# Third layer of a four-layer Perceiver kernel: head pairs by fours in row and column groups, sums by ones, turned bank scores with a norm from a Gram product

### Which function is being tuned?

```python
x = x + _L2_xattn_ref(_layernorm(x), ctx_1024, ctx_1024, mask, Wq, bq, Wk, bk, Wv, bv, Wo, bo)
x = x + _L2_attn_ref(_layernorm(x), k, v)

def _L2_xattn_ref(query, key, value, mask, ...):      # 16 heads of 16, 256 keys
    q, k, v = heads(query @ Wq.T + bq), heads(key @ Wk.T + bk), heads(value @ Wv.T + bv)
    scores = einsum('bhqd,bhkd->bhqk', q, k) / sqrt(16)
    scores = where(mask[:, None, None, :], -1e9, scores)
    ctx = einsum('bhqk,bhkd->bhqd', softmax(scores), v)
    return merge(ctx) @ Wo.T + bo

def _L2_attn_ref(q, k, v):                            # bank of 2048 rows
    scores = einsum('btd,nd->btn', q, k)
    norm = linalg.norm(scores, axis=-1, keepdims=True)
    gated = gelu(scores / norm * sqrt(2048))
    return einsum('btn,no->bto', gated, v)
```

### What was edited?

Four head pairs form a quad, one unit per tile and half of the heads. Its scores are eight products on four row groups into four banks, its mixes 32 products: 16 with the values of a pair (32 columns) as weights, into four column groups, and 16 with ones as weights, which give every head's sum in the same layout. The mixed output so comes out turned, and the transposes of the output and their copies go. Mask and minimum are one DVE instruction for each half of a unit; six score buffers and eight buffers of turned probabilities take the place of two each. The bank rows are turned once and multiplied to a Gram matrix; the squared norm of a token's scores is then its row of x times Gram, dotted with x. Each token is scaled by it ahead of the scores, which are made turned (bank rows by tokens, 512 tokens at a time), so that gelu gives what the mix takes and the transposes of the gated scores go. For the first four tiles this preparation stands inside the cross attention.

```diff
--- before.py
+++ after.py
+    QUADS, UNITS_E, CELLS = 2 * TILES, 8 * TILES, 16
...
+    KEYS_AT, VALUES_AT, PROJECT_AT = {0: 0, 6: 1}, {2: 0, 7: 1}, 3
+    TURN_AT, Z_AT, SCALED_AT = {41: 0, 44: 1}, {49: 0, 52: 1}, {57: 0, 60: 1}
...
+        def least(u):
+            if u % 8 == 0:
+                dve.wait_ge(S("l2x keymask"), u // 8 + 1)
+            dve.wait_ge(S("l2x scores"), u // 4 + 1)
+            if u >= 6:
+                dve.wait_ge(S("l2x probs turned"), u - 5)
+            for b in range(2):
+                cut = slice(b * KEYS, (b + 1) * KEYS)
+                nc.vector.tensor_tensor_reduce(SM2[u % 6][:, cut], bank(u % 4)[:, cut], KEYMASK[u // 8 % 2][:, b, :], -1.0, 3e38,
+                                               ALU.add, ALU.min, LEAST2[u % 6][:, b:b + 1]).then_inc(S("l2x least"), 1)
+
+        def divide(q):
+            t, blk = q // 2, q % 2
+            dve.wait_ge(S("l2x mixed"), q + 1)
+            c.do(nc.vector.reciprocal(RECS2E, bank(6)[:, 256:512]))
+            nc.vector.tensor_tensor(MIXED2.rearrange("p b s q -> p (b s q)"), bank(6)[:, 0:256], RECS2E, ALU.mult)\
+                .then_inc(S("l2x divided"), 1)
+            dve.wait_ge(S("l2x divided"), q + 1)
+            c.do(nc.vector.tensor_scalar(PART2, MIXED2[:, :, 0, :], HEAD_OF[:, 0:1], None, ALU.mult))
+            if t >= 2:
+                dve.wait_ge(S("l2x y"), t - 1)
+            nc.vector.scalar_tensor_tensor(OT2[t % 2][:, blk, :].rearrange("p (b q) -> p b q", q=SEQ), MIXED2[:, :, 1, :],
+                                           HEAD_OF[:, 1:2], PART2, ALU.mult, ALU.add).then_inc(S("l2x oT"), 1)
+
...
+        def squares(g, pair, ps):
+            dve.wait_ge(S("l2a z"), 2 * g + pair + 1)
+            for n in range(2):
+                t = 4 * g + 2 * pair + n
+                nc.vector.tensor_tensor_reduce(JUNK, ps[:, n * D:(n + 1) * D], XNE[:, t, :], 1.0, 0.0, ALU.mult, ALU.add,
+                                               SQUARES[:, t:t + 1]).then_inc(S("l2a squares"), 1)
+                dve.wait_ge(S("l2a squares"), 4 * g + 2 * pair + n + 1)
+
+        def scale(g):
+            in_turn(rstd_of(HALVES[g], c, 4, SQUARES[:, HALVES[g].cols], 0.0))
+            dve.wait_ge(S("l2a x turned"), DC * (g + 1))
+            for t in tiles_of(g):
+                nc.vector.tensor_scalar(XNE[:, t, :], XNE[:, t, :], AllTiles.rstd[:, t:t + 1], 2048.0 ** 0.5, ALU.mult, ALU.mult)\
+                    .then_inc(S("l2a scaled"), 1)
+
...
-            dve.wait_ge(S("l2a squares"), 4 * (t + 1))
-            c.do(nc.vector.tensor_reduce(LENGTH.one[0][:], SQUARES, AX, ALU.add))
-            in_turn(rstd_of(LENGTH, c, 1, LENGTH.one[0][:], 0.0))
-            if t:
-                dve.wait_ge(S("l2a gelu"), 4 * t)
-            nc.vector.tensor_scalar(LENGTH.one[4][:], LENGTH.rstd[:, 0:1], 2048.0 ** 0.5, None, ALU.mult)\
-                .then_inc(S("l2a norm"), 1)
-            if t:
-                add(t - 1, "l2a", SIDE[1][:, 0:D], None)
-            for q in (1, 3):
-                dve.wait_ge(S("l2a gelu turned"), 4 * t + q + 1)
-                nc.vector.tensor_copy(GATED_T[:, 512 * q:512 * (q + 1)], TURNS_E[(4 * t + q) % 3])\
-                    .then_inc(S("l2a gT by vector"), 1)
...
+        for v in range(UNITS_E + 3):
+            if v < UNITS_E:
+                least(v)
+            w = v - 3
+            t, r = w // 8, w % 8
+            if w < 0:
+                continue
+            if w >= 5 and w % 4 == 1:
+                divide((w - 5) // 4)
+            if t + 1 < TILES and r in VALUES_AT:
+                keep_values(t + 1, VALUES_AT[r], bank(7))
+            if t and r == PROJECT_AT:
+                residual(t - 1)
+                if t == 4:
...
-                nc.scalar.activation(GATED[:, 512 * q:512 * (q + 1)], bank(q), ACT.Square, accum_out=SQUARES[:, q:q + 1])\
-                    .then_inc(S("l2a squares"), 1)
-            act.wait_ge(S("l2a norm"), t + 1)
-            for q in range(4):
-                nc.scalar.activation(GATED[:, 512 * q:512 * (q + 1)], bank(q), ACT.Gelu, scale=LENGTH.one[4][:])\
-                    .then_inc(S("l2a gelu"), 1)
-            for q in (0, 2):
-                act.wait_ge(S("l2a gelu turned"), 4 * t + q + 1)
...
+        for n in range(2 * CELLS):
+            act.wait_ge(S("l2a scores"), n + 1)
+            if n < 4:
+                act.wait_ge(S("l2x mixed"), QUADS)
+            else:
+                act.wait_ge(S("l2a mixed"), n - 3)
+            nc.scalar.activation(GATED_T[n % 4], bank(n % 3), ACT.Gelu).then_inc(S("l2a gelu"), 1)
...
+        def bank_lengths(g, pair, at):
+            if pair == 0:
+                pe.wait_ge(S("l2a xnT"), DC * (g + 1))
+                pe.wait_ge(S("gram"), DC)
+            banks.wait(at)
+            for n in range(2):
+                t = 4 * g + 2 * pair + n
+                last = product(bank(at)[:, n * D:(n + 1) * D], lambda i: XNT_ALL[:, i, t * P:(t + 1) * P],
+                               lambda i: GRAM[:, i, :], DC)
+            last.then_inc(S("l2a z"), 1)
+            banks.until(at, S("l2a squares"), 4 * g + 2 * pair + 2)
+
+        def scores(q):
+            t, blk = q // 2, q % 2
+            pe.wait_ge(S("l2x queries"), 4 * t + 2 * blk + 2)
+            pe.wait_ge(S("l2x ks"), DC * t + blk + 1)
+            for b in range(2):
+                for n in range(4):
+                    if b == 0:
+                        banks.wait(n)
+                    at, rows = 8 * (2 * blk + b) + 2 * n, slice(32 * n, 32 * n + 32)
+                    last = nc.tensor.matmul(bank(n)[:, b * KEYS:(b + 1) * KEYS],
+                                            QUERIES_APART[t % 2][rows, at:at + 2, :].rearrange("p h t -> p (h t)"),
+                                            KT2[t % 2][rows, blk, b * KEYS:(b + 1) * KEYS], start=True, stop=True)
+            last.then_inc(S("l2x scores"), 1)
+            for n in range(4):
+                banks.until(n, S("l2x least"), 2 * (4 * q + n) + 2)
+
+        def turn(u):
+            pe.wait_ge(S("l2x probs"), 2 * u + 2)
+            banks.wait(4 + u % 2)
+            for i in range(4):
+                last = nc.tensor.transpose(bank(4 + u % 2)[:, i * P:(i + 1) * P], SM2[u % 6][:, i * P:(i + 1) * P], ident)
+            last.then_inc(S("l2x probs turned"), 1)
+            banks.until(4 + u % 2, S("l2x probsT"), u + 1)
+
+        def mix(q):
+            t, blk = q // 2, q % 2
+            pe.wait_ge(S("l2x probsT"), 4 * q + 4)
+            pe.wait_ge(S("l2x vs"), 2 * t + 2)
+            banks.wait(6)
+            for sums in range(2):
+                for b in range(2):
+                    for k in range(2):
+                        for n in range(4):
+                            pair = 4 * blk + n
+                            last = nc.tensor.matmul(bank(6)[32 * n:32 * n + 32, 256 * sums + P * b:256 * sums + P * (b + 1)],
+                                                    K["ones"][:, 0:32] if sums else
+                                                    VALUES[t % 2][:, 2 * b + k, 32 * pair:32 * pair + 32],
+                                                    PT2[(4 * q + n) % 8][:, (2 * b + k) * P:(2 * b + k + 1) * P],
+                                                    start=(k == 0), stop=(k == 1))
+            last.then_inc(S("l2x mixed"), 1)
+            banks.until(6, S("l2x divided"), q + 1)
+
...
+        for n in range(8):
+            banks.wait(n % 4)
+            for m in range(4):
+                last = nc.tensor.transpose(bank(n % 4)[:, m * P:(m + 1) * P],
+                                           E["l2a_k"][:, m % 2, (2 * n + m // 2) * P:(2 * n + m // 2 + 1) * P], ident)
+            last.then_inc(S("rows turned"), 1)
+            banks.until(n % 4, S("rows kept"), n + 1)
...
+            if g == 0:
+                pe.wait_ge(S("rows kept"), 8)
+                for i in range(DC):
+                    banks.wait(4 + i)
+                    product(bank(4 + i)[:, 0:D], lambda n: BANK_ROWS[:, n, i * P:(i + 1) * P], lambda n: BANK_ROWS[:, n, :],
+                            CELLS).then_inc(S("gram made"), 1)
+                    banks.until(4 + i, S("gram"), i + 1)
+        for w in range(UNITS_E):
+            t, r = w // 8, w % 8
+            turn(w)
+            if w % 4 == 1 and w // 4 + 1 < QUADS:
+                scores(w // 4 + 1)
+            if w >= 5 and w % 4 == 1:
+                mix((w - 5) // 4)
+            if t + 1 < TILES and r in KEYS_AT:
+                keys(t + 1, KEYS_AT[r], 7)
+            if t + 1 < TILES and r in VALUES_AT:
+                values(t + 1, VALUES_AT[r], 7)
+            if t and r == PROJECT_AT:
...
-        def turn_gated(t):
-            for q in range(4):
-                n = 4 * t + q
-                pe.wait_ge(S("l2a gelu"), n + 1)
-                if n >= 3:
-                    kept = [m for m in range(n - 2)]
-                    pe.wait_ge(S("l2a gT by scalar"), sum(m % 2 == 0 for m in kept))
```

(42 more changed lines are left out.)

### Where does the old version spend its time?

One profiled execution on the slowest core, in us unless ns is written; L12 is line 12 of the kernel. 1 busy time (PEld: TensorE's weight loads), 2 busy tenths in 40 slices (PEclk: granted clock), 3 DMA queues, 4 the chain that ended last, 5 costly groups with the idle time before them and its releaser, 6 DMA issues. The chain is left out here.

```text
span 1981.3 us, 23593 instructions
## 1 busy us (share of the span) xinstructions
PE 1486.6 (75%) x8677; PEld 1057.0 (53%) x8678; DVE 780.6 (39%) x2522; ACT 570.9 (29%) x1252; POOL 267.0 (13%) x272
## 2 busy tenths in 40 slices
PE   6999997339991886236999979954999937818993
PEld 3567765227771444122666656644887823416772
DVE  6752456721104547862455542240100035630102
ACT  2224763012110343241444434411222202202120
POOL 0002432030003142002122100002000032030003
PEclk9999999669995898657788869966999968858996
DMA  5120000543332300001000000005555412024342
GB/s 213 43 102 6 17 12 1 227 151 117 117 96 73 75 1 1 0 0 43 11 23 22 1 1 1 1 7 191 170 186 191 153 56 83 1 88 145 114 142 75
DMA packets 59651, 146.52 MB, mean 74 GB/s; under 512 B 16181, under 2 KB 40786, under 8 KB 50834
## 3 DMA queue, kind: packets, MB, share of 16 engines
q1 hardware_dynamic: 54930, 132.43, 19.6%
q0 software_dynamic: 4608, 12.59, 2.0%
HBM read 124.09 MB, written 20.89 MB: 73 GB/s over the span
## 5 line engine op out<-in xcount | busy, mean ns | idle before, releaser
L347 PE MATMUL PS<-work 128*128 128x256 f32 (+4 forms) x2248 | 520.2, 391 | 13.7 <-PEq L272 10.9
L347 PEld LDWEIGHTS PS<-work 128*128 128x128 f32 (+2 forms) x2248 | 407.4, 183 | 115.9 <-issue 27.1
L1553 ACT ACTIVATE work<-PS,work 128x256 f32<-128x256 f32 (+2 forms) x248 | 121.6, 490 | 374.9 <-PE PS L347 374.9
L347 PE MATMUL PS<-params,work 128*128 128x256 f32 (+1 forms) x616 | 152.6, 401 | 21.8 <-DVE X L1808 19.6
L347 PEld LDWEIGHTS PS<-params,work 128*128 128x128 f32 x616 | 116.1, 210 | 44.7 <-issue 24.5
L1571 DVE TENSOR_TENSOR work<-PS,work 128x256 f32<-128x256 f32 (+2 forms) x78 | 33.0, 423 | 255.0 <-PE PS L347 255.0
L1588 POOL DMA_INDIRECT work<-slots_out,work x48 | 45.5, 948 | 611.9 <-SPq L1584 426.5
L347 PE MATMUL PS<-XNT_all,params 128*128 128x512 f32 (+2 forms) x304 | 117.0, 540 | 8.8 <-DVE work L764 2.3
L1561 DVE COPY work<-PS 128x256 f32<-128x256 f32 (+2 forms) x56 | 22.3, 440 | 253.9 <-PE PS L1285 253.9
L1285 PE MATMUL PS<-constants,work 128*128 128x128 f32 x156 | 25.4, 286 | 103.7 <-DMA work<-slots_in 103.6
L1324 POOL DMA_INDIRECT slots_in<-XN_all,work x48 | 50.4, 1049 | 388.6 <-DVE work L1445 374.9
(11 more groups left out here) (368 smaller groups left out, 2216.3 us busy)
## 6 DMA issues: line engine op xcount, KB each, us to landing
work<-l2f_experts SPq DMA_DIRECT2D x28, 1024.0 KB, 5.2
work<-l0f_experts SPq DMA_DIRECT2D x14, 1024.0 KB, 5.3
work<-l3f_experts SPq DMA_DIRECT2D x14, 1024.0 KB, 5.2
slots_out<-work SPq DMA_DIRECT2D x68, 128.0 KB
work<-ctxT SPq DMA_DIRECT2D x16, 512.0 KB, 7.9
work<-slots_in SPq DMA_DIRECT2D x62, 128.0 KB, 2.2
params<-params_e SPq DMA_DIRECT2D x1, 4354.0 KB, 31.7
XN_all<-ctx SPq DMA_DIRECT2D x8, 512.0 KB, 3.5
```

The lines of the kernel that those rows point to most:

```text
L347: last = nc.tensor.matmul(out_, lhsT(i), rhs(i), start=(first and i == 0), stop=(last_ and i == n - 1))
L1553: nc.scalar.activation(HT[n % 2][:, j, :], PS[:, k % 4 * 512:k % 4 * 512 + size], ACT.Gelu, bias=B1[n % 2][:, j:j + 1]).then_inc(S("gelu"), 1)
```

### How fast was the old version?

| what | value |
|---|---|
| time, median of 3 runs | 1985.7 us |
| the profiled execution: its time, its span | 1983.16 us, 1981.3 us |
| TensorE (PE) busy over the span | 1486.6 us, 75% |
| first exp to the last copy of a turned output in the changed cross attention | 943.08 to about 1159 us |
| 40 us from 1040: PE, DVE, ACT busy, granted clock | 37.33, 22.67, 18.68 us, 0.88 |
| 40 us from 1200, bank attention: PE, DVE, ACT busy, clock | 40.00, 9.29, 16.38 us, 1.00 |
| 40 us from 1240: PE busy, clock | 40.00 us, 1.00 |
| 160 us from 1160: PE busy in all | 142.45 us |

### What happened to the run time?

Run time went down by 3.6%.

The kernel after takes 1912.9 us (median of 4 runs, 1910.51 to 1915.65), against 1983.65 us for the kernel before in the same rounds: a ratio of 0.9643, 95% interval 0.9622 to 0.9664.

The account below looks back on a forecast made before the run. TensorE was taken to bound both changed stages, so its work and waits count. Gains of 20 (bank attention) and 23 (cross attention) less 5 (setup) make 38, so 1948 us, range 1915 to 1972.

Parts of the forecast that it names:

- the cross attention: Second layer's cross attention, about 216 us before: scores, waits, mixes, output transposes and added bank preparation together gain about 23 us.
- kept products: Cross attention, products the change leaves alone: the transposes stay, and no term counts a gain in such products' own time.
- TensorE's waits for exp: Cross attention, 15.8 us of waits at the transposes: should mostly go with deeper buffers, taken as a gain of 12 us.
- The scores: Cross attention scores: 41.5 us with two row groups side by side, 27 with four, a gain of 14.
- the mixes: Cross attention mixes: 512 products, 128 columns wide instead of 17, 45 us with four groups; nothing gained on 46.4.
- The feared rival: Cross attention mixes: four column groups not side by side, 143 us instead of 46.4, time near 2045 us; slower given 0.06.
- The setup: Setup stage: added Gram products and 32 transposes, but no longer through a single bank; a loss of about 5 us.
- The products for the Gram matrix: Setup stage: 32 added products at 0.45 us each by the bank mixes' price, 14 us.
- The bank attention: Bank attention: about 143 us to about 122, a gain of 20, as gated-score transposes and norm waits go.
- DVE below TensorE: Cross attention: DVE pays 421 ns for each masked minimum, and wide reciprocals, but stays below TensorE.

### Why was the prediction right in direction and wrong in size?

**The main cause.** The kernel went from 1983.65 to 1912.9 us, and 47.5 of these 71 us fell in the cross attention (220.8 to 173.3 us), where the forecast had 23. Most of them came from TensorE being kept at its full clock, and fewer from the array work that was saved. Before, TensorE waited 1.33 us for exp once a tile, because DVE stood waiting for the next tile's values ahead of a maximum that was due, and for some 3 to 6 us behind that wait the granted clock was 0.50; the mean of the stage was 0.81. When DVE kept those values one unit later and nothing else was changed, the kernel before took 1952.6 us, 29 us less than the 1981.5 of the same rounds, its cross attention 193.6 us, and a middle tile 21.8 us instead of 25.5. So 27 of the 47.5 us can be had without saving any array work. The changed kernel's middle tile takes 21.95 us. The mean clock of its stage is 0.98.

An estimate from the traces agrees. TensorE's busy time in stretches of 2 us, each times its granted clock, adds up to 166 us at the full clock in the cross attention of the kernel before, to the same 166 with the one reorder, and to 145 in the changed kernel. Its busy time fell from 204.8 to 148.3 us; by this estimate 21 of these 56.5 us are saved array work and 36 are clock. Against them stand 9 us of added idle time.

The Trainium skill, page "TensorE: Matmul & The Clock Gate", section "What's actually happening", says that the clock has two levels, half and full, and that the lower is the default from which activity releases it. The trace agrees on the levels: 0.50 and 1.00 are those of the 2 us stretches, and the readings between them lie where it changes.

**The step that failed: prices taken at the clock of before, with the clock left as it was.** The forecast added up TensorE's work and waits, and let the transposes of probabilities, keys, values and output projections stand at the time they took before. These products fell from 129.9 to 102.1 us. All but about 1 us of that, for one output projection that moved into the next stage, is the same work. The forecast called TensorE the bound because it was busy 37 of 40 us; the granted clock of those 40 us was 0.88, so part of that busy time was half-clock time. That the total came within 2 us of the range is in part luck, since terms missed both ways: 27 us of kept products were put at nothing, scores and mixes gained 29 us and not 14, and the waits cost 9 us where 12 were to be saved.

**The waits: those for exp went as forecast, but others came, and the buffers did something else.** The forecast took 12 us off TensorE's waits for exp, for deeper buffers. These waits did fall, from 15.8 to 4.8 us. But TensorE now waits 10.5 us for DVE to empty the bank that keys, values and output projections share, and 6.6 us for the masked minimum, and its idle time in the stage rose from 16.0 to 25.0 us. The deeper buffers are not what took the waits for exp away, as with two score buffers instead of six they are 5.4 us. What the buffers do is let DVE run ahead: with two the changed kernel took 1966.8 us, and in the traced execution the stage took 223.3 us, DVE waited 108.8 us for a buffer, and TensorE idled 54.8 us at a clock of 0.91. So without them 54 of the 71 us go, in waits and in clock together, and a forecast of waits for exp alone missed the larger share.

**The array work: direction right, both terms too small, and in the middle tiles not seen in the time.** The scores went from 41.5 to 23.6 us (27 forecast), the mixes from 46.4 to 34.9 (45 forecast, from the first layer's price for two column groups and a guess for four). The first layer's 137 ns a product halves to 68 with four groups. The feared rival, that the four column groups do not run side by side, was tried by issuing the mixes one group after the other: 186 ns a product instead of 61, and 1976.2 us in a single run. The danger was real, but 63 us and not the 97 that the rival's price gave, and it would not have made the kernel slower than before. That price, 279 ns, was the mean of one record, and records overlap. The Trainium skill, page "TensorEngine Tiling (Array Packing)", section "Theoretical Speedup", gives up to four times for a dimension of 32; 186 to 61 ns is 3.0 times here. In the middle tiles the saved work turned into waits, most of them for DVE: TensorE is busy 18.9 of a tile's 21.95 us, and all of 21.8 us in the old kernel without its wait.

**First and last tile.** Between the old kernel without its wait (193.6 us in this stage) and the changed one (173.3) lie 20 us. Up to the output projection of the first tile they take 39.5 and 29.3 us, from there to that of the seventh tile 132.5 and 138.3 (the changed kernel prepares the first half of the bank attention in that piece), and from there to the first bank scores 21.6 and 5.7. In the old kernel without its wait the first piece ran at a mean clock of 0.78 and the last at 0.50, as the last tile has no next tile's keys and values to make. Five needless key products in those places, 9.5 us of work, lifted the last piece to 0.93 and cost no time. The changed kernel's clock reads 1.00 from 1048 to 1120 us, and it makes its last mixes and its last output projection only behind the first bank scores. How the 20 us divide between clock, order and saved array work was not taken apart by a run.

**The setup.** A loss of 5 us was forecast and 3.6 us were gained. The products for the Gram matrix took 14.0 us as forecast (14). The trace shows what can have given back more, though no run tested it: the setup's idle time fell from 20.0 to 6.3 us with several banks in use, its clock rose from 0.75 to 0.96, and the transposes of the bank rows lie in the wait for the context's DMA.

**The bank attention was right.** Forecast 143 to 122 us, a gain of 20; measured 138.4 to 120.4, a gain of 18.1. Scores and mixes kept their price (60.2 us for the mixes, 58 forecast), the transposes of the gated scores and the waits for the norm went, and TensorE is busy 118.8 of 120.4 us at a clock of 1.00.

**DVE below TensorE: true as a share, but not free.** DVE is busy 110.4 of 173.3 us in the changed cross attention, where the forecast saw half of its time free; sixteen reciprocals take 1757 ns each, 28.1 us in all. Yet TensorE waits 10.5 us for the values that DVE keeps and 6.6 for the masked minimum, as the two engines wait for each other in program order.

### What carries over to other kernels?

Before pricing a change of a stage, read the granted clock of the stage in stretches of a few microseconds. Here a wait of 1.33 us that came back in every tile cost 3.7 us a tile (25.5 against 21.8), and one reorder on another engine removed it (29 us for one line). Products that a change does not touch have to be priced anew if the change moves such waits. Busy time at half the clock hides spare time: once TensorE ran at its full clock, work taken from it in the middle tiles showed as waits, not as time, while work added to it by mixes that no longer share the array showed in full (63 us).

### What was not expected of the hardware?

The length of a wait does not tell by itself whether the clock falls. In the kernel before it fell after a wait of 1.33 us; in the kernel after, a wait of 1.68 us for DVE comes once a tile (ahead of 1014.95 and 1036.90 us), and the stretches of 4 us around it read 1.00, with TensorE busy as little as 2.32 of 4 us. Behind the first 7 us of the stage only a wait of 4.82 us, behind the norm in the middle of the stage, was followed by a lower reading, 0.57. What differs between the two was not settled.

Row groups and column groups differ in how much the order mattered here. Scores in sets of two row groups ran as fast as over four in turn (1.16 and 1.15 us for eight products), while mixes in runs of eight on one column group took three times as long. The Trainium skill, page "TensorEngine Tiling (Array Packing)", section "Key Properties", says that different tiles work independently of each other; that agrees with the scores. Scores issued one row group after the other were not tried.
